# Two attention and expert layers on one core: the turn between the layers overlapped, idle products in the opening, weights loaded in parts, and three orders in FFN 1

## The edit

1. Idle products (`idle_products`): products of the identity with itself into a bank that nobody reads, 3, 2 and 11 of them at three places before period -1, and three (later two) in each step of period -1.
2. The turn from FFN 0 to layer 1: the last two down products and the transposes of the last block's sum go into steps 0 to 2 of layer 1's period 0, the copy of the sum to ScalarE's step 1, its addition to VectorE's step 3, and the last maximum of batch 8 one unit earlier. The query projection of those steps takes bank M. FFN 0's buffers move up by 12 KB in SBUF (`first_heads`): the addresses of the first three heads' exponentials hold none of them.
3. FFN 0's weights come in three loads each instead of one, after six periods instead of two.
4. In layer 1's last period the gathers stand at steps 3, 5, 10 and 13 instead of 3, 5, 6 and 7, and `experts_of_first` at 14 instead of 9.
5. In FFN 1 a unit's SiLU goes ahead of the copy of the block's sum before it.
6. The last three tiles are output groups of their own.

```diff
@@ -55,7 +55,7 @@
-OUT_GROUPS = [range(g, min(g + 2, TILES)) for g in range(0, TILES, 2)]
+OUT_GROUPS = [range(g, g + 2) for g in range(0, TILES - 3, 2)] + [range(g, g + 1) for g in range(TILES - 3, TILES)]
 COLUMNS, ORDER = {}, 0
@@ -76,7 +76,8 @@
-FFN_0, FFN_1 = 48, 208
+LOADED = 6
+FFN_0, FFN_1 = 48, 240
 SHARED_EARLY = 5
@@ -255,8 +256,9 @@
         ffn0 = ExitStack()
+        sbuf("first_heads", [P, 3, KC, SQ], FP32, ffn0)
+        silu0 = sbuf("silu0", [P, 2, BLK], FP32, ffn0)
         w_there = sbuf("w_there", [P, 2 * GROUP, BLK], FP32, ffn0)
-        silu0 = sbuf("silu0", [P, 2, BLK], FP32, ffn0)
         hid0 = sbuf("hid0", [P, 4, BLK], FP32, ffn0)
@@ -464,6 +466,13 @@
+            def idle_products(m, times):
+
+                pe.wait_ge(ident_cast, 1)
+                bank_free(m)
+                for _ in range(times):
+                    nc.tensor.matmul(bank[m], ident16[:, :], ident16[:, :].unsqueeze(1).to_broadcast([P, 4, P]), start=True, stop=True)
+
@@ -533,10 +542,17 @@
+                    if n == B and step < LAG:
+                        down_0(NB * UNITS - LAG + step)
+                    if n == B and step == 2:
+                        finish_0(NB - 1, M)
+                    if b < 0:
+                        idle_products(2 * TPAIR + (step >= K_FIRST[0]), 2 if step >= K_FIRST[0] else 3)
+
                         if step in (0, 1):
-                            q_project(n + 2, m, (step,))
+                            q_project(n + 2, M if n == B else m, (step,))
                         if step in (5, 6, 7, 8):
@@ -618,7 +634,7 @@
                 pe.wait_ge(w_low, EP + 1)
-                pe.wait_ge(ld_down, 16)
+                pe.wait_ge(ld_down, 48)
                 for m in range(NB * UNITS):
@@ -676,9 +692,6 @@
                         max_turn(B, 0)
-                for m in range(NB * UNITS - LAG, NB * UNITS):
-                    down_0(m)
-                finish_0(NB - 1, M)
@@ -699,7 +712,7 @@
                 fn = FC[c][1]
-                pe.wait_ge(ld_down, 112)
+                pe.wait_ge(ld_down, 144)
                 pe.wait_ge(su_mul, n + 1)
@@ -831,8 +844,11 @@
             v_project(1, 5)
+            idle_products(2 * TPAIR, 3)
             x_turn(1, 0)
+            idle_products(2 * TPAIR, 2)
             q_project(1, 1)
+            idle_products(2 * TPAIR, 11)
             for b in range(-1, B):
@@ -923,13 +939,17 @@
                 for step in range(STEPS):
+                    if n == B and step == 1:
+                        act.wait_ge(u_mul, NB * UNITS)
                     if b >= 0:
                         exponential(n, step)
+                    if n == B and step == 1:
+                        copy_sum_0(NB - 1)
                         if step == 1:
-                            copy_q(n + 2, m)
+                            copy_q(n + 2, M if n == B else m)
                         if step in (6, 8):
@@ -1043,7 +1063,6 @@
                     nc.scalar.activation(silu0[:, m % 2, :], bank[m % 2], ACT.Silu).then_inc(silu_done, 1)
-                copy_sum_0(NB - 1)
@@ -1084,17 +1103,17 @@
                 split_y(n)
+                shared_silu(3)
                 copy_sum_1(0)
-                shared_silu(3)
                 copy_scores(B - 2, WEIGHT)
                 for n in range(SHARED_EARLY + 1, NB * len(FC)):
+                    shared_silu(n)
                     if n % len(FC) == 0:
                         copy_sum_1(n // len(FC) - 1)
-                    shared_silu(n)
                     if n - SHARED_EARLY - 1 < len(GU_LATE):
@@ -1234,6 +1253,8 @@
+                    if n == B and step == 3:
+                        add_sum_0(NB - 1, M)
                     if b >= 1 and step == 3:
@@ -1270,10 +1291,11 @@
                             plan_first(bank[FREE])
-                        if step in (5, 6, 7):
-                            for t in range(3 * step - 12, 3 * step - 9):
+                        if step in (5, 10, 13):
+                            first = {5: 3, 10: 6, 13: 9}[step]
+                            for t in range(first, first + 3):
                                 gather_token(t)
-                        if step == 9:
+                        if step == 14:
                             experts_of_first()
@@ -1413,9 +1435,10 @@
                     nc.vector.tensor_tensor(hid0[:, m % 4, :], bank[2 + m % 2], silu0[:, m % 2, :], ALU.mult).then_inc(u_mul, 1)
-                    if 37 <= m and m % 2:
+                    if 37 <= m < NB * UNITS - 1 and m % 2:
                         maximum(B, (m - 37) // 2)
-                add_sum_0(NB - 1, M)
+                    if m == NB * UNITS - 2:
+                        maximum(B, STEPS - 1)
@@ -1753,7 +1776,7 @@
-                pool.wait_ge(ld_ffn, FFN_0)
+                pool.wait_ge(ld_ffn, FFN_0 + 16 * (u // LOADED))
                 split_weights(eh[:, u, :, :], e_lo[:, u, :, :], e_nat[:, u, :, :])
@@ -2051,7 +2074,17 @@
                 nc.sync.dma_start(gate_bias[:, :], A["L0_ffn_gate_bias"].partition_broadcast(P)).then_inc(ld_ffn, 16)
-                nc.sync.dma_start(e_nat[:, :, :, :], A["L0_gu"]).then_inc(ld_ffn, 16)
+                load_experts(0)
+
+            def load_experts(part):
+
+                u = slice(LOADED * part, min(LOADED * (part + 1), EP + 1))
+                sp.wait_ge(ld_ffn, FFN_0 + 16 * (part - 1))
+                nc.sync.dma_start(e_nat[:, u, :, :], A["L0_gu"][:, u, :, :]).then_inc(ld_ffn, 16)
+
+            def load_down_0(part):
+                u = slice(LOADED * part, min(LOADED * (part + 1), EP + 1))
+                nc.sync.dma_start(down0[:, u, :], A["L0_down"][:, u, :]).then_inc(ld_down, 16)
@@ -2115,8 +2148,10 @@
                     load_ffn_0()
-                if n == 1:
-                    nc.sync.dma_start(down0[:, :, :], A["L0_down"]).then_inc(ld_down, 16)
+                if n in (1, 2):
+                    load_experts(n)
+                if n in (3, 4, 5):
+                    load_down_0(n - 3)
                 if layer and b == 5:
```

## The computation

```python
x = x + L0_xattn(layernorm(x), ctx, ctx, mask, wq, bq, wk, bk, wv, bv, wo, bo)  # 16 heads of 8
x = x + L0_ffn(layernorm(x), ...)   # 32 experts, 8 of them per token, weighted, and a shared one
x = x + L1_xattn(layernorm(x), ctx, ctx, ...)   # 16 heads of 8, q and k rotated by position
x = x + L1_ffn(layernorm(x), ...)   # 8 experts, 1 per token, gated by a sigmoid, and a shared one
# an expert or a shared part: (silu(x @ wg) * (x @ wu)) @ wd
```

## Where the time went without the edit

| | us |
|---|---|
| median of 3 runs | 704.29 (703.99 to 708.37) |
| profiled execution | 704.54 |
| its span, first to last instruction | 703.2 |
| mean granted TensorE clock | 0.972 |
| TensorE busy | 650.3 (92%) |
| VectorE busy | 520.5 (74%) |
| GpSimd busy | 412.0 (59%) |
| ScalarE busy | 400.3 (57%) |

### Its profile

How to read it: one execution, slowest core, us unless ns; L and a number is a source line. 1 busy time by engine, 2 the same in 40 slices (tenths; PEclk the granted TensorE clock), 3 DMA queues, 4 the chain that set the end, 5 groups by cost and what they waited for, 6 DMA issues and landing times.

```text
span 703.2 us, 14101 instructions
## 1 busy us (share of the span) xinstructions
PE 650.3 (92%) x5245; PEld 343.3 (49%) x5245; DVE 520.5 (74%) x933; ACT 400.3 (57%) x567; POOL 412.0 (59%) x613
## 2 busy tenths in 40 slices
PE   4599999999999999999999979999999999898997
PEld 3133343434343667666665633334334343365996
DVE  4788999999888793833554557899998988666453
ACT  2057777778768624322222256787787777644442
POOL 3544658667412256769845582877977744647444
PEclk9659999999999999999999988999999999999999
DMA  5828633641500785675943205555655645104401
GB/s 167 220 84 256 169 125 80 154 123 38 136 2 3 132 188 130 152 162 160 214 126 81 67 24 136 148 147 154 164 150 122 147 109 173 41 24 133 120 31 38
DMA packets 66024, 84.95 MB, mean 121 GB/s; under 512 B 7712, under 2 KB 48560, under 8 KB 64192
## 3 DMA queue, kind: packets, MB, share of 16 engines
q1 hardware_dynamic: 63280, 79.44, 45.3%
q0 software_dynamic: 1760, 3.62, 1.6%
q10 hardware_dynamic: 916, 1.00, 0.6%
HBM read 57.57 MB, written 25.80 MB: 119 GB/s over the span
## 4 chain that ended last, share of the span: by engine, by line
PE 73%; ACT 12%; DVE 6%; POOL 3%; issue 3%; DMA 2%; SPq 1%; ACTq 0%; DVEq 0%; POOLq 0%
PE pair L487 12%; ACT prob L902 10%; PE misc L500 7%; PE outs L607 7%; PE outs L500 7%; PE pair L455 6%; PE pair L355 6%; PE pair L357 5%; PE pair L356 5%; PE misc L408 3%; DVE negmax L1184 2%; PE outs L393 2%; PE outs L439 1%; POOL hid L1844 1%; PE misc L511 1%
## 5 line engine op out<-in xcount | busy, mean ns | idle before, releaser
L1184 DVE TENSOR_REDUCE negmax<-pair 128x2 f32<-128x1024 f32 x256 | 306.2, 1211 | 41.1 <-PE pair L455 36.5
L902 ACT ACTIVATE prob<-pair 128x1024 f32<-128x1024 f32 x256 | 260.0, 1024 | 95.4 <-PE pair L487 90.8
L487 PE MATMUL pair<-qstack,kstack 54*128 54x256 bf16 x1024 | 102.6, 279 | 20.8 <-ACT prob L902 19.3
L455 PE MATMUL pair<-kstack,qstack 51*128 51x512 bf16 (+1 forms) x512 | 103.4, 400 | 8.1 <-DVE negmax L1184 5.2
L1415 DVE TENSOR_TENSOR hid<-pair,silu 128x512 f32<-128x512 f32 x68 | 46.6, 687 | 71.5 <-PE pair L357 53.1
L487 PEld LDWEIGHTS pair<-qstack,kstack 54*128 54x128 bf16 x1024 | 30.2, 95 | 127.9 <-ACT prob L902 102.0
L1045 ACT ACTIVATE silu<-pair 128x512 f32<-128x512 f32 x68 | 40.5, 598 | 87.8 <-PE pair L357 85.8
L500 PE MATMUL outs<-prob,vaug 128*32 128x256 f32 x1024 | 86.2, 402 | 0.0
L500 PE MATMUL misc<-prob,vaug 128*32 128x256 f32 x1024 | 81.0, 391 | 1.6 <-DVE x L1212 1.3
L607 PE MATMUL outs<-hid,down 128*128 128x512 f32 x136 | 69.8, 595 | 1.7 <-POOL hid L1844 1.5
L355 PE MATMUL pair<-xT,eh 128*128 128x512 f32 x136 | 70.3, 517 | 0.0
(11 more groups left out here) (286 smaller groups left out, 1072.5 us busy)
## 6 DMA issues: line engine op xcount, KB each, us to landing
kstack<-k_terms SPq DMA_DIRECT2D x30, 384.0 KB
w_here<-w_rows SPq DMA_DIRECT2D x32, 256.0 KB, 5.2
w_there<-w_rows SPq DMA_DIRECT2D x32, 256.0 KB, 5.2
k_terms<-kparts SPq DMA_DIRECT2D x16, 384.0 KB, 2.6
qstack<-q_terms SPq DMA_DIRECT2D x30, 192.0 KB, 4.9
ctx_nat<-in_ctxT SPq DMA_DIRECT2D x16, 256.0 KB, 3.4
k_terms<-kparts SPq DMA_DIRECT2D x16, 256.0 KB, 2.9
w_nat<-in_L_gu SPq DMA_DIRECT2D x9, 352.0 KB, 3.8
```

The lines of the kernel that those rows point to most:

```text
L455: return nc.tensor.matmul(to, qstack[n % 3][rows, g, qt * P:(qt + 1) * P], kstack[n % 3][rows, g, :], start=True, stop=True)
L487: e = nc.tensor.matmul(bank[m + r][:, k * SQ:(k + 1) * SQ], kstack[n % 3][rows, g, (c + k) * P:(c + k + 1) * P], qstack[n % 3][rows, g, :] ...
L902: nc.scalar.activation(prob[:, quad % 2, 2 * g:2 * g + 2, c:c + 2, :].rearrange("p j c q -> p j (c q)"), pair[t_pair(n, step)][:, :, :], A ...
L1184: nc.vector.tensor_reduce(negmax[:, n % 2, 2 * g:2 * g + 2, qt], pair[score_pair(n, step)][:, :, :], AX.X, ALU.max, negate=True).then_inc( ...
```

## Expected

TensorE, 73% of the span, was taken to bound the kernel, its clock at half in the opening and after FFN 0. 2.5 + 0 + 3.2 + 4.1 + 0.3 + 0.5 + 0.9 = 11.5, giving 693.0 us; 8-in-10 range 691.0 to 697.5.

## Measured

New time over old: 0.9916, so faster.

| | before | after |
|---|---|---|
| median of 10 runs each, us | 703.67 (702.21 to 708.37) | 698.69 (695.65 to 704.13) |
| profiled execution | 704.54, span 703.2, clock 0.972 | 695.65, span 694.3, clock 1.000 |
| share of TensorE in the chain that ended last | 73% | 65% |

The ratio is 0.9916 (0.9889 to 0.9942): some 5 us won on the medians, 11.5 forecast, and the time lies above the range. The ratios further down leave out four runs in a slower state (712.60 us of turn_only, 710.34 of no_idle, 780.93 of q_first and 870.09 of ng_q_max_idle), while the medians there hold every run.

What follows compares the result with a forecast made beforehand.

Steps and rivals of the forecast that it cites:

- the turn's clock: Layer 1's period 0, steps 3 to 9: clock stays at 2.4 GHz, 9.15 us instead of 13.23, winning 4.1 us.
- the idle products: Opening: products hidden in TensorE's waits keep the clock full, so period 0 and two earlier score pairs win 2.5 us.
- weights in parts: Layer 0: FFN 0's weights loaded in three parts each; nothing waited for the single load, so 0 us won.
- turn, overlap: FFN 0 to layer 1: exponentials start before the last down products finish, so step 3 comes 3.2 us earlier.
- gathers: Layer 1's last period: splitting the gathers removes TensorE's 1.60 us wait for VectorE, winning 0.3 us, bounds 0 and 1.6.
- FFN 1 and last scatters: FFN 1's SiLU ahead of the copy wins 0.5 us; at the end, earlier scatters win 0.9 us.
- if TensorE never falls silent: Opening: the condition for the full clock on which period 0's 2.11 us and 0.4 us before step 0 rested.
- the opening's clock falls all the same: Rival for the opening: products are only padding, 2.5 us are lost, total 695.5 us; chance 0.10.
- The 0.4 in front of step 0: Just before period 0: two pairs of products at half their price, winning 0.4 us of the 2.5.
- Cover of the opening: Opening: idle products fit inside the 2.94 us wait and VectorE's 1.14 us steps, costing nothing at full clock.
- late next: Layer 0: if split weight loads made SP late, `stack_max` and with it step 8 of a period would be late.
- the one named as next: Layer 1's last period: TensorE would wait instead at `y_turn` in step 14, behind GpSimd's sorts and scale.

Runs made afterwards that it cites:

- turn_only: The kernel before with only the overlapped turn from FFN 0 to layer 1 added; median 701.89 us, ratio 0.9950 to the kernel before.
- no_idle: The changed kernel without the idle products; median 703.32 us, ratio 0.9967 to the kernel before.
- q_first: The changed kernel with layer 1's write of the query's parts ahead of the stacked keys' loads on SP's queue; 700.53 us, ratio 0.9923 to the kernel before.
- ng_q_max_idle: The changed kernel with old gathers, query writes first, layer 0's maxima before stacked queries, and idle products in period 0; 695.77 us, ratio 0.9864 to before.
- before_again: The kernel before, unedited, executed once more for a second trace; 708.85 us.
- no_gather: The changed kernel with the gathers of layer 1's last period back in their old order; 698.60 us, ratio 0.9897 to the kernel before.
- half_idle: The changed kernel with each idle product cut into two of half the width; 702.31 us, ratio 0.9958 to the kernel before.
- late_no_gather: The kernel before with only FFN 1's SiLU order and the last output groups changed; 703.42 us, ratio 0.9980 to the kernel before.

## Review

### Why the prediction was wrong

Two steps failed most: the turn's clock, whose 4.1 us were taken from one execution and are 1.2 on the mean of five others, and the idle products, whose 2.5 us rested on TensorE never falling silent in the opening. Waits on SP's queue and the gathers' order took back more.

| term of the sum | forecast | shown by the traces |
|---|---|---|
| idle products | 2.5 | 1.0 by the clock, less 1.0 of waits in layer 0: 0 (medians: 0.2 alone, 3.1 when taken out) |
| weights in parts | 0 | at most a share of those waits |
| turn, overlap | 3.2 | 3.1, less perhaps 1 of waits in layer 1 |
| turn, clock | 4.1 | 1.2 (0.7 to 1.7; 4.0 in one trace) |
| gathers | 0.3 | 0, and a loss of 1 to 4 where the clock falls, 5 of 8 traces: −1.6 on the mean |
| FFN 1 and last scatters | 1.4 | 1.7 |

**Idle products.** The price was right: 1.30 us for six early in the opening's chain, 0.22 each, and period −1 kept its pace. The step that failed is "if TensorE never falls silent". It was read for period −1, where the products are, and not for period 0, where steps 0 to 2 have scores alone. Of ten traces with products ahead of period 0 alone, seven show a fall near 45 us and three none. Period 0, its wait at the end left out, is 1.2 us longer than at the full clock on the mean (0 to 4.0), without the products 2.2 (1.6 to 2.9, seven traces). The rival "the opening's clock falls all the same" had a chance of 0.10 and came in seven of the ten traces, at part of its price. The 0.4 in front of step 0 are not there: step 0 starts at 40.05 on the mean of the traces with products, at 40.06 without. The chain after shows both, the price and why:

```profile
19.88 1.30 PE pair L474 x6
...
38.25 0.39 PE pair L457 x2
38.64 0.54 PE pair L474 x2
39.18 0.34 PE pair L496 x4
```

Two idle products stand between the last plain scores and step 0's transposed ones. From the start of those plain scores to step 0's exponential it is 1.30 us after (38.25 to 39.55) and 1.07 before (38.84 to 39.91).

```profile
38.84 0.60 PE L455 MATMUL pair<-kstack,qstack 51*128 51x512 bf16 x2 [0.22 <-DVE negmax L1184]
```

**Cover of the opening.** The forecast made the periods after period 0 move along with it. Seven traces without the products lose 0 to 0.2 us at the ends of layer 0's periods (time over 1.60 from a period's last exponential to the next one's first), eight with them in one piece and layer 0's old order of SP's queue 0.6 to 1.7, mean 1.1. Two things that were priced at nothing meet there: 56 products more in the program move a load of instructions among SP's issues, and the weights' loads lie in the same queues. The prediction named `stack_max` as late next, and step 8 of a period as the place; it was `stack_max`, at step 0.

**The turn's overlap** went as worked out, copies in front of step 2 included: 3.06 for 3.2. On ScalarE the table load started 0.01 us after the SiLU's end, and the exponential 0.02 us after the load's. The Trainium skill, "ScalarE: Activation LUTs", What ACT_TABLE_LOAD costs, counts a drain of about 1.38 us more; the trace shows none, as the prediction took it. What may have failed is again the cover further on: in layer 1's periods the stacked queries come last on SP's queue, and q_first shows that their lateness makes the plain scores wait. The traces with the overlap as it was put lose 1.4 to 4.3 us at the first steps of layer 1's periods, mean 2.6; those with the old turn 0.2 to 3.5, mean 1.5. The forecast's execution, with 0.2, was the best of them. The ranges overlap, so that the overlap itself costs this 1 us is likely and not shown.

**The turn's clock** is the largest miss. The mechanism holds: with the overlap none of twelve traces shows a fall between 400 and 425 us, without it all six do. The step that failed is the size: 4.1 us were read from one execution; five other traces with that turn lose 0.7 to 1.7 there, mean 1.2. The other executions of the kernel before lose their time elsewhere: before_again, for example, has TensorE idle 1.49 us ahead of the plain scores at 563.98, and its clock at 0.50 for 13.65 us from 563.65. So the total gave no warning.

**The gathers.** The wait of 1.60 us did go, and the one named as next took its place, larger:

```profile
600.28 0.44 PE L531 MATMUL outs<-ident,xn 128*128 128x128 f32 x2 [2.30 <-DVE xn L1195]
```

One wait of 2.30 us stands where 1.60 and 0.69 stood. The sum's 0.3 left out that the new order could cost the clock, which fell near 605 us in 5 of 8 traces with it and in none of ten without. Whether VectorE and GpSimd also kept each other waiting no run shows.

**FFN 1 and the end** are right: the wait of 0.56 us is gone, and the last three scatters of the changed kernel follow the one before them at once.

```profile
689.53 0.96 POOL L1951 DMA_INDIRECT out_x<-rows,token_of  x1 [0.30 <-issue]
690.79 0.96 POOL L1951 DMA_INDIRECT out_x<-rows,token_of  x1 [0.30 <-issue]
692.06 0.96 POOL L1951 DMA_INDIRECT out_x<-rows,token_of  x1 [0.30 <-issue]
```

The terms as the traces show them give 0 + 2.1 + 1.2 − 1.6 + 1.7 = 3.4 us, an estimate from few traces, against 3.6 to 5.0 on the medians of three comparisons. The idle products, at 0 here, are the term that the medians leave most open.

### To carry to other kernels

A lead is kept only where the next queue has slack: after each gain, look for the transfer that the following period waits for, and order a small write ahead of large loads where something waits for it. A clock term belongs to the execution it was read from, so take it from several traces. Filling one thin stretch can leave the next one to lose the clock, and an order that spreads work off TensorE can cost more by its clock than by its wait.

### What was not expected of the hardware

- Products that nobody reads slowed SP's queue: in 29 of the 30 periods where a 16 KB load of instructions began 9.5 to 10.2 us in, the three DMA issues for the keys took 2.4 to 3.3 us (1.72 in the other, no_gather's period 1), and 1.6 in all 51 periods with no such load near these issues.
- A transfer of 6 KB took 6.01 us behind stack loads, and writes of 64 to 192 KB some 5.8 us behind the keys' loads of 768 KB, some 2 us ahead of them.
- Some waits go with a fall of the clock, others don't: in no_idle, half_idle and late_no_gather waits of the plain scores of 1.4, 2.1 and 1.8 us in period 1 of layer 1 stand beside the start of a stretch at 0.50 (from 438.0, 435.7 and 441.6 us); after waits of 1.8 and 1.9 us in period 4 of the first two it stayed full.
